# Windowed attention with latent memory and a ternary FFN on eight cores: ScalarE's tanh and latent copy ahead of the exponentials, and the order of the projection groups on TensorE

## The chip, the cores and the metric

One Trainium2 chip, all 8 cores. Each core computes two of the 16 sequences by itself; the cores exchange nothing. The time is the device time of the slowest core in microseconds. A profile shows one execution, on its slowest core (core 4 here).

## What is computed

One layer of a model on x of 16 x 2048 x 1024 (float32), in two halves, each followed by a sum with its input and a layer norm without weights:

```python
x = layernorm(x + attention(x))
x = layernorm(x + ffn(x))
```

Attention has 16 heads of 64 with a window of the 128 tokens before each token, and beside it a remote branch: x is averaged over chunks of 32 tokens into 64 latents, 4 heads of 64 attend to the latents of earlier chunks, and a gate mixes both.

```python
q, k, v = split(x @ qkv_w + qkv_b)
local   = softmax(q k^T / 8, only 0 < dist <= 128) v         # 16 heads
rk, rv  = split(mean_over_32_tokens(x) @ rkv_w + rkv_b)
lat_out = softmax(rq rk^T / 8, earlier chunks only) rv       # rq = x @ rq_w, 4 heads
remote  = lat_out @ rout_w + rout_b
gate    = sigmoid(local @ gl_w + remote_h @ gr_w)            # per head
out     = (gate * local + (1 - gate) * remote) @ out_w + out_b
```

The FFN is silu(gate) * up with 4096 inner channels, weights rounded to -1, 0, 1 times a scale and activations rounded to 8 bits per token.

## The kernel before

**Units and steps.** A core's 4096 tokens are cut into 16 units of 256 (`NU`), and each unit has 8 steps `j`: a step is the local attention of four heads for 128 tokens, so there are 128 steps with scores (`NS`). The steps are a software pipeline over all engines. In step s TensorE computes the scores of s (`t_scores`, L512 to L519, into PSUM banks 0 and 1), transposes the probabilities of s - 2 (`t_trans`, L529, bank 2) and multiplies those of s - 3 with the values (`t_pv`, L547, bank 3). VectorE masks and takes the maximum of s (`v_max`, L864 and L867) and normalizes s - 3 (`v_nrm`, L878 and L886). ScalarE copies the transposed probabilities of s - 2 out (`a_pt`, L1370) and computes the four exponentials of s (`a_exp`, L1362). GpSimd masks s - 2 (`g_sel`, L1569 and L1571). `t_scores` of s waits for the exponentials of s - 1, since the banks are the same: the round of scores, maximum, exponentials, next scores is the shortest that a step can be.

**Filler groups.** Behind these three, TensorE does in each step some of the other matmul groups of the neighbouring units, as the list `FILL` has them: `q`, `k`, `v` (projections of the next unit, L452 and L463; four groups each), `rq`, `rkv` (L474, L486, L490), `x` (transposes of the input two units ahead), `ls`, `at`, `lpv` (the latent attention: L567 and L571, L581, L590), `r` (remote output, L602), `lt` (transposes of the local output, L556), `g` (the gate, L614 and L615) and `o` (output projection, L624 and L627). An entry is (kind, part, offset of its unit). All of them share banks 4 to 7 in turn: group n writes bank 4 + n mod 4 and, before it does, waits for the copy-out of group n - 4 (`fill_before`, `t_bank`). Which instruction that is stands in `LEAVES`: ScalarE for `q` (L1351), `at` (L1391), `lpv` (L1398), `lt` (L1378), `x` (L1343) and `g`, whose copy-out is the tanh (L1404); VectorE for `k` (L895), `v` (L905), `rq` (L928), `rkv` (L940, L944), `r` (L978), `ls` (L957, L959) and `o` (L1017).

```python
n = fill_number(kind, part, u) - 4        # fill_before
```

**The mix.** For each quarter of a unit's channels the gate's tanh and GpSimd's difference d = local - remote (`g_diff`, L1544, four in step 4) go into VectorE's `v_mix` (L988, L991). `t_o` needs all four mixes of its unit.

**Orders by hand.** Every engine runs its own program in order; the orders are written out per step in `tensor_attention`, `vector_attention`, `scalar_attention`, `gpsimd_attention` and `sync_attention`, and must fit `FILL`. Beside all this the FFN's weights are prepared in the attention phase. In steps 0 to 47 the absolute values of 96 slabs are summed (`v_p1` on VectorE, L1022, in even steps; `a_p1` on ScalarE, L1412). From step 52 on the slabs come again and are rounded (`g_p2` on GpSimd, L1554; `a_p2` on ScalarE, L1419) and stored on ScalarE's DMA queue (`a_tape`, L1425), four in three steps. SyncE loads the slabs. The FFN follows when attention is done, and its code is the same in both kernels.

## Time and profile before

| | |
|---|---|
| time, median of 3 runs | 2458.67 us (2389.76 to 2530.65) |
| the profiled execution | 2387.58 us |
| its span on the slowest core (core 4) | 2386.0 us (the eight: 2368.1 to 2386.0) |
| busy: TensorE / VectorE / ScalarE / GpSimd | 2139.2 / 1684.6 / 758.6 / 448.2 us |
| mean granted TensorE clock of core 4 | 0.959 |

Busy times are sums of an engine's instructions over the whole span; a busy TensorE is not one at its peak, as its matmuls overlap. The granted clock is given in parts of 2.4 GHz. The attention phase with its weights' preparation takes the first 900 us or so, the FFN the rest. In the rows, L12 is line 12 of the kernel before, xN the number of instructions merged in one row, and what stands in brackets behind a row is how long its engine stood idle ahead of it and what released it.

### The profile page before, as it was taken

The numbers are of one execution on the slowest core, as the hardware profiler recorded it, in microseconds if no ns is written. First come the engines' busy times: TensorE is split into PE (matmuls) and PEld (weight loads), VectorE is DVE, ScalarE is ACT, GpSimd is POOL, SyncE is SP. The second block draws the span as 40 slices with busy tenths as digits, with TensorE's granted clock in tenths as the row PEclk, the third lists the DMA queues.
The fourth block names the chain that finished last, engine by engine and source line by source line (L and its number), as shares of the span: only waits on it lengthen the run. The fifth ranks groups of instructions, "written<-read, shape, count | busy, mean of one in ns | idle before, by whom it ended". The sixth has DMA issues, their size and how long they took to land.

```text
span 2386.0 us, 42432 instructions; the slowest of 8 cores (2368.1 to 2386.0 us)
## 1 busy us (share of the span) xinstructions
PE 2139.2 (90%) x13474; PEld 1151.5 (48%) x13474; DVE 1684.6 (71%) x2862; ACT 758.6 (32%) x1474; POOL 448.2 (19%) x576
## 2 busy tenths in 40 slices
PE   3788888989999965498999999999999999999997
PEld 2456655656666642144444444444444444444443
DVE  3778787877877784466885875875866866828864
ACT  1466665666667661121210210211201201201100
POOL 1033332555555561000000000000000000000001
PEclk9899999999999987699999999999999999999998
DMA  9866665455666542322243332332332332322312
GB/s 286 219 195 203 196 213 185 139 182 169 192 191 194 190 154 102 144 92 106 89 163 121 132 133 97 126 140 106 133 135 98 141 140 89 124 73 105 124 71 106
DMA packets 91685, 345.76 MB, mean 145 GB/s; under 512 B 10704, under 2 KB 23376, under 8 KB 77136
## 3 DMA queue, kind: packets, MB, share of 16 engines
q1 hardware_dynamic: 63504, 285.83, 35.0%
q10 hardware_dynamic: 23040, 46.15, 5.1%
q0 software_dynamic: 4928, 11.08, 2.9%
q8 instruction: 117, 1.92, 0.3%
q14 instruction: 96, 0.79, 0.1%
HBM read 291.18 MB, written 62.91 MB: 148 GB/s over the span
## 4 chain that ended last, share of the span: by engine, by line
PE 71%; DVE 7%; ACT 5%; issue 5%; DVEq 5%; DMA 5%; ACTq 1%; POOL 0%; SPq 0%; POOLq 0%
PE ps L748 32%; PE ps L797 19%; PE ps L452 6%; PE ps L627 4%; DMA slab<-tff 2%; PE ps L463 2%; ACT P L1362 2%; DVEq L990 1%; DVE pm L1225 1%; DVEq L866 1%; PE ps L529 1%; DVEq L1226 1%; ACT qT L1351 1%; PE ps L547 1%; PE ps L474 1%
## 5 line engine op out<-in xcount | busy, mean ns | idle before, releaser
L748 PE MATMUL ps<-xqT,ring 128*128 128x512 bf16 x4096 | 895.6, 380 | 9.2 <-DVE inner L1199 7.8
L748 PEld LDWEIGHTS ps<-xqT,ring 128*128 128x128 fp8e4 x4096 | 399.7, 98 | 491.2 <-issue 20.1
L1498 ACT ACTIVATE sg<-ps,mcols 128x512 f32<-128x512 f32 x256 | 175.9, 687 | 1061.4 <-PE ps L748 995.4
L797 PE MATMUL ps<-ring,q 128*128 128x512 fp8e4 x2048 | 445.4, 379 | 1.6 <-ACT xqT L1480 1.6
L797 PEld LDWEIGHTS ps<-ring,q 128*128 128x128 bf16 x2048 | 200.0, 98 | 241.4 <-issue 4.3
L1199 DVE TENSOR_TENSOR inner<-sg,ps 128x512 f32<-128x512 f32 x256 | 175.3, 685 | 183.2 <-PE ps L748 181.2
L1225 DVE TENSOR_REDUCE pm<-inner 128x512 f32<-128x2048 f32 x56 | 206.3, 3685 | 2.7 <-DVE inner L1199 2.4
L1362 ACT ACTIVATE P<-ps,nmax 128x128 bf16<-128x128 f32 x512 | 146.2, 374 | 146.4 <-DVE nmax L867 146.0
L1174 DVE TENSOR_TENSOR qt<-inner,sxbc 128x512 f32<-128x512 f32 x256 | 175.5, 686 | 3.8
L452 PE MATMUL ps<-xhT,wk 128*128 128x256 bf16 x1024 | 137.5, 297 | 39.2 <-ACT th L1404 33.7
L1184 DVE TENSOR_SCALAR q<-qt 128x512 bf16<-128x512 f32 x256 | 107.8, 421 | 89.1 <-PE ps L797 89.0
L1608 POOL TENSOR_TENSOR ors<-omv,cols 128x1 f32<-128x1 f32 x32 | 13.1, 410 | 790.4 <-DVE omv L1283 790.4
L1569 POOL TENSOR_SCALAR_AFFINE_SELECT PTm<-PT 128x512 bf16<-128x512 bf16 x120 | 78.7, 656 | 366.6 <-ACT PT L1370 366.4
L452 PEld LDWEIGHTS ps<-xhT,wk 128*128 128x128 bf16 x1024 | 106.8, 106 | 66.2 <-issue 46.5
L627 PE MATMUL ps<-wo,mixT 128*128 128x512 bf16 x512 | 125.3, 389 | 7.3 <-DVE mixT L991 7.1
L452 PE MATMUL ps<-xhT,wq 128*128 128x256 bf16 x1024 | 125.8, 282 | 3.1 <-DVE vT L905 1.8
L463 PE MATMUL ps<-wv,xhT 128*128 128x512 bf16 x512 | 119.5, 383 | 9.9 <-DVE wv L845 9.4
L1608 POOL TENSOR_TENSOR yrs<-ymv,cols 128x1 f32<-128x1 f32 x32 | 7.0, 219 | 594.8 <-DVE ymv L1125 594.8
L1554 POOL TENSOR_SCALAR slab<-slab,mcols 128x1024 f32<-128x1024 f32 x96 | 110.9, 1160 | 16.4 <-DMA slab<-tff 16.1
L452 PEld LDWEIGHTS ps<-xhT,wq 128*128 128x128 bf16 x1024 | 101.1, 101 | 20.3 <-issue 3.7
L1419 ACT ACTIVATE slab<-slab,cols 128x1024 fp8e4<-128x1024 f32 x96 | 109.9, 1179 | 0.0
L1370 ACT ACTIVATE PT<-ps 128x512 bf16<-128x512 bf16 x128 | 76.7, 599 | 86.4 <-PE ps L529 85.6
(151 smaller groups left out, 2490.2 us busy)
## 6 DMA issues: line engine op xcount, KB each, us to landing
slab<-tff SPq DMA_DIRECT2D x192, 512.0 KB, 5.4
ring<-tape SPq DMA_DIRECT2D x96, 1024.0 KB, 4.7
res<-xin SPq DMA_DIRECT2D x32, 512.0 KB, 5.2
y1d<-res SPq DMA_DIRECT2D x32, 512.0 KB, 6.3
ys<-y1d SPq DMA_DIRECT2D x32, 512.0 KB, 7.0
y1nd<-ys ACTq DMA_DIRECT2D x32, 512.0 KB, 2.9
yb<-y1nd SPq DMA_DIRECT2D x32, 512.0 KB, 6.8
yout<-yb ACTq DMA_DIRECT2D x32, 512.0 KB, 2.7
```

Of the source, the lines that this page charges most:

```text
L452: mm = e.matmul(pf(bk, j * 256, (j + 1) * 256), w[:, (och * 8 + k) * 128:(och * 8 + k + 1) * 128], xh(u, k), start=(k == 0), stop=(k == 7))
L463: mm = e.matmul(pf(bk), xh(u, k, g * 128, (g + 1) * 128), A("wv")[:, k * 1024 + h * 512:k * 1024 + (h + 1) * 512], start=(k == 0), stop=(k ...
L627: mm = e.matmul(pf(bk), A("mixT")[:, c * 256 + g * 128:c * 256 + (g + 1) * 128], A("wo")[:, c * 1024 + h * 512:c * 1024 + (h + 1) * 512], ...
L748: mm = e.matmul(pf(bs + og % 4), seg[:, ((og % 8) * 8 + k) * 128:((og % 8) * 8 + k + 1) * 128], A("xqT")[:, (i % 2) * 4096 + k * 512:(i % ...
L797: mm = e.matmul(pf(bk + t), A("q2")[:, kk * 512 + t * 128:kk * 512 + (t + 1) * 128], seg[:, (kk % 16) * 512:(kk % 16 + 1) * 512], start=(k ...
L1174: e.tensor_tensor(A("qt")[:, (c % 2) * 512:(c % 2 + 1) * 512], A("inner")[:, c * 512:(c + 1) * 512], A("sxbc"), ALU.mult).then_inc(sm["v_q ...
L1199: e.tensor_tensor(A("inner")[:, c * 512:(c + 1) * 512], A("sg")[:, (c % 2) * 512:(c % 2 + 1) * 512], pf(bank_s(i) + (2 * c + 1) % 4), ALU. ...
L1225: e.tensor_reduce(A("pm"), src, AX.X, ALU.max, apply_absolute_value=True)
L1362: op = e.activation(A("P")[:, o:o + 128], pf(n // 2, n % 2 * 128, n % 2 * 128 + 128), AF.Exp, bias=A("nmax")[:, (s % 2) * 4 + n:(s % 2) * ...
L1419: e.activation(A("slab8")[:, (k % 4) * 1024:(k % 4 + 1) * 1024], A("slab")[:, (k % 4) * 1024:(k % 4 + 1) * 1024], AF.Sign, bias=A("cols")[ ...
L1498: e.activation(A("sg")[:, (c % 2) * 512:(c % 2 + 1) * 512], pf(bank_s(i) + (2 * c) % 4), AF.Silu, scale=A("mcols")[:, 0:1]).then_inc(sm["a ...
L1554: e.tensor_scalar(w, w, A("mcols")[:, mcol:mcol + 1], MAGIC, ALU.mult, ALU.add).then_inc(sm["g_p2"], 1)
```

## The change

On TensorE the order of the filler groups moves: the latent product `lpv` comes ahead of the query groups of step 1, which are now three; every key group comes ahead of where it was, k0 in step 2, k1 in step 3, k2 and k3 in step 4; value groups likewise, so that step 7 has none. On VectorE the copy-outs of keys and values follow, and in step 5 mix 2 comes ahead of the value copies. On ScalarE the latent copy `a_lpv` (step 1) and the four tanh `a_th` (step 4) come ahead of the exponentials of their step, and the query copies 1 to 3 all follow in step 1. No instruction is added or removed, and no DMA is moved in its order.

The bank waits that change by this are: lpv waits for o2 (before q0), q1 for o3 (o2), q2 for q0 (o3), r0 for lpv, r1 for q1, r2 for q2 (q1, q2, lpv), k0 for r1 (rkv), lt1 for r2, ls for r3, rq for rkv (r1, r2, r3), k1 for k0 (g0), g3 for k1 (k0), k2 for g0 (g1), k3 for g1 (g2), x0 for g2 (g3), x1 for g3 (k1). What v0 to v3, o0 to o3, lt0, q0 and q3, r3, at, g0 to g2 wait for stays, and so does rkv on r0.

```diff
--- before.py
+++ after.py
@@ -47,13 +47,13 @@
 
 
 FILL = [[("o", 2, -2), ("o", 3, -2), ("q", 0, 1), ("at", 0, -1)],
-        [("q", 1, 1), ("q", 2, 1), ("lpv", 0, -1)],
-        [("q", 3, 1), ("r", 0, -1), ("r", 1, -1), ("r", 2, -1), ("r", 3, -1), ("rkv", 0, 0)],
-        [("lt", 1, -1), ("ls", 0, 0), ("rq", 0, 1), ("k", 0, 1)],
-        [("g", 0, -1), ("g", 1, -1), ("g", 2, -1), ("g", 3, -1), ("k", 1, 1), ("k", 2, 1)],
-        [("k", 3, 1), ("x", 0, 2), ("x", 1, 2), ("v", 0, 1)],
-        [("v", 1, 1), ("v", 2, 1)],
-        [("v", 3, 1), ("o", 0, -1), ("o", 1, -1), ("lt", 0, 0)]]
+        [("lpv", 0, -1), ("q", 1, 1), ("q", 2, 1), ("q", 3, 1)],
+        [("r", 0, -1), ("r", 1, -1), ("r", 2, -1), ("r", 3, -1), ("rkv", 0, 0), ("k", 0, 1)],
+        [("lt", 1, -1), ("ls", 0, 0), ("rq", 0, 1), ("k", 1, 1)],
+        [("g", 0, -1), ("g", 1, -1), ("g", 2, -1), ("g", 3, -1), ("k", 2, 1), ("k", 3, 1)],
+        [("x", 0, 2), ("x", 1, 2), ("v", 0, 1), ("v", 1, 1)],
+        [("v", 2, 1), ("v", 3, 1)],
+        [("o", 0, -1), ("o", 1, -1), ("lt", 0, 0)]]
 FLAT = [f for fs in FILL for f in fs]
 NF = len(FLAT)
 
@@ -662,19 +662,20 @@
                     if old:
                         t_at(e, v - 1)
                 if j == 1:
+                    if old:
+                        t_lpv(e, v - 1)
                     if new:
                         t_qk(e, "q", v + 1, 1)
                         t_qk(e, "q", v + 1, 2)
-                    if old:
-                        t_lpv(e, v - 1)
+                        t_qk(e, "q", v + 1, 3)
                 if j == 2:
-                    if new:
-                        t_qk(e, "q", v + 1, 3)
                     if old:
                         for i in range(4):
                             t_r(e, v - 1, i)
                     if now:
                         t_rkv(e, v)
+                    if new:
+                        t_qk(e, "k", v + 1, 0)
                 if j == 3:
                     if old:
                         t_lt(e, v - 1, 1)
@@ -682,28 +683,25 @@
                         t_ls(e, v)
                     if new:
                         t_rq(e, v + 1)
-                        t_qk(e, "k", v + 1, 0)
+                        t_qk(e, "k", v + 1, 1)
                 if j == 4:
                     if old:
                         for i in range(4):
                             t_g(e, v - 1, i)
                     if new:
-                        t_qk(e, "k", v + 1, 1)
                         t_qk(e, "k", v + 1, 2)
+                        t_qk(e, "k", v + 1, 3)
                 if j == 5:
-                    if new:
-                        t_qk(e, "k", v + 1, 3)
                     if v + 2 < NU:
                         t_x(e, v + 2, 0)
                         t_x(e, v + 2, 1)
                     if new:
                         t_v(e, v + 1, 0)
+                        t_v(e, v + 1, 1)
                 if j == 6 and new:
-                    t_v(e, v + 1, 1)
                     t_v(e, v + 1, 2)
+                    t_v(e, v + 1, 3)
                 if j == 7:
-                    if new:
-                        t_v(e, v + 1, 3)
                     if old:
                         t_o(e, v - 1, 0)
                         t_o(e, v - 1, 1)
@@ -1069,42 +1067,41 @@
                             v_r(e, v - 1, i)
                     if now:
                         v_rkv(e, v)
+                    if new:
+                        v_k(e, v + 1, 0)
                 if j == 3:
                     if now:
                         v_lsub(e, v)
                     if new:
                         v_rq(e, v + 1)
-                        v_k(e, v + 1, 0)
+                        v_k(e, v + 1, 1)
                 if j == 4:
                     if old:
                         v_mix(e, v - 1, 0)
                     if new:
-                        v_k(e, v + 1, 1)
+                        v_k(e, v + 1, 2)
                     if old:
                         v_mix(e, v - 1, 1)
                     if new:
-                        v_k(e, v + 1, 2)
+                        v_k(e, v + 1, 3)
                 if j == 5:
-                    if new:
-                        v_k(e, v + 1, 3)
                     if v == -1:
                         for n in range(9, len(STAGED)):
                             v_cast(e, n)
+                    if old:
+                        v_mix(e, v - 1, 2)
                     if new:
                         v_v(e, v + 1, 0)
-                    if old:
-                        v_mix(e, v - 1, 2)
+                        v_v(e, v + 1, 1)
                 if j == 6:
                     if old:
                         v_mix(e, v - 1, 3)
                     if new:
-                        v_v(e, v + 1, 1)
                         v_v(e, v + 1, 2)
+                        v_v(e, v + 1, 3)
                 if j == 7:
                     if now:
                         v_lp(e, v)
-                    if new:
-                        v_v(e, v + 1, 3)
                     if old:
                         v_y1(e, v - 1, 0)
                         v_y1(e, v - 1, 1)
@@ -1435,6 +1432,11 @@
                 s = 8 * v + j
                 if 0 <= s - 2 < NS:
                     a_pt(e, s - 2)
+                if j == 1 and old:
+                    a_lpv(e, v - 1)
+                if j == 4 and old:
+                    for i in range(4):
+                        a_th(e, v - 1, i)
                 if 0 <= s < NS:
                     a_exp(e, s)
                 if j == 0:
@@ -1442,22 +1444,13 @@
                         a_q(e, v + 1, 0)
                     if old:
                         a_at(e, v - 1)
-                if j == 1:
-                    if new:
-                        a_q(e, v + 1, 1)
-                        a_q(e, v + 1, 2)
-                    if old:
-                        a_lpv(e, v - 1)
-                if j == 2 and new:
-                    a_q(e, v + 1, 3)
+                if j == 1 and new:
+                    for i in range(1, 4):
+                        a_q(e, v + 1, i)
                 if j == 3 and old:
                     a_lt(e, v - 1, 1)
-                if j == 4:
-                    if now:
-                        a_lexp(e, v)
-                    if old:
-                        for i in range(4):
-                            a_th(e, v - 1, i)
+                if j == 4 and now:
+                    a_lexp(e, v)
                 if j == 5 and v + 2 < NU:
                     a_x(e, v + 2, 0)
                     a_x(e, v + 2, 1)
```

## Rows read from the trace of the kernel before

**Rows 1.** Windows by phase: microseconds, busy time (instructions) by engine, granted clock, DMA.
```profile
395.60:860.70 465.10, 421.07 (x3927) 286.61 (x3925) 367.03 (x770) 302.15 (x621) 255.62 (x282) 0.97 0.56 177
```

**Rows 2.** TensorE's waits, 120 to 860.7: us in total, times, longest.
```profile
PE ps L452 <- ACT th L1404: 33.7, 14, 3.0
PE ps L602 <- ACT qT L1351: 21.4, 13, 2.6
```

**Rows 3.** Timeline of TensorE, steps 4 to 8 of one unit: start, length, engine, line.
```profile
629.00 0.39 PE L512 MATMUL ps<-kT,qT 64*128 64x256 bf16 x4
...
633.94 5.32 PE L452 MATMUL ps<-xhT,wk 128*128 128x256 bf16 x32 [2.25 <-ACT th L1404]
639.19 0.39 PE L512 MATMUL ps<-kT,qT 64*128 64x256 bf16 x4
...
640.00 1.91 PE L452 MATMUL ps<-xhT,wk 128*128 128x256 bf16 x16
...
644.46 0.39 PE L512 MATMUL ps<-kT,qT 64*128 64x256 bf16 x4
...
649.56 0.40 PE L512 MATMUL ps<-kT,qT 64*128 64x256 bf16 x4 [0.68 <-ACT P L1362]
...
657.03 0.39 PE L512 MATMUL ps<-kT,qT 64*128 64x256 bf16 x4
```

**Rows 4.** Windows round the wait for the first tanh, columns as in rows 1.
```profile
629.00:634.00 5.00, 2.75 (x26) 1.37 (x26) 3.05 (x8) 4.04 (x10) 3.31 (x5) 1.00 0.72 243
634.00:637.20 3.20, 3.20 (x18) 2.35 (x19) 2.42 (x2) 2.10 (x4) 3.20 (x3) 0.56 0.03 6
637.20:639.20 2.00, 2.00 (x18) 1.49 (x16) 1.89 (x2) 0.00 (x0) 2.00 (x3) 0.85 0.76 252
```

**Rows 5.** Timeline of all engines, step 4 of the same unit: ScalarE and GpSimd.
```profile
631.46 1.14 ACT L1362 ACTIVATE P<-ps,nmax 128x128 bf16<-128x128 f32 x4 [0.71 <-DVE nmax L867]
...
632.13 5.38 POOL L1544 TENSOR_TENSOR d<-localT,hr 128x512 f32<-128x512 bf16 x4
...
632.99 2.07 ACT L1404 ACTIVATE th<-ps 128x512 bf16<-128x512 f32 x4
```

**Rows 6.** Timeline of VectorE, steps 4 and 5 of the same unit.
```profile
633.70 1.23 DVE L988 SCALAR_TENSOR_TENSOR d<-th,d 128x512 f32<-128x512 bf16 x1 [1.81 <-ACT th L1404]
...
637.25 0.69 DVE L895 TENSOR_TENSOR kT<-ps,bcols 128x512 bf16<-128x512 f32 x1 [0.75 <-PE ps L452]
...
641.19 0.75 DVE L864 COPY_PREDICATED ps<-newer,ps 128x256 f32<-128x256 uint8 x2
...
644.63 0.70 DVE L905 TENSOR_TENSOR vT<-ps,bv 128x512 bf16<-128x512 f32 x1 [0.74 <-PE ps L463]
```

**Rows 7.** Timeline of all engines in a unit of the first phase.
```profile
263.19 1.49 DVE L988 SCALAR_TENSOR_TENSOR d<-th,d 128x512 f32<-128x512 bf16 x1 [2.42 <-POOL d L1544]
...
270.21 0.75 DVE L864 COPY_PREDICATED ps<-newer,ps 128x256 f32<-128x256 uint8 x2
...
273.16 0.39 PE L512 MATMUL ps<-kT,qT 64*128 64x256 bf16 x4
```

**Rows 8.** Line L988, first half of a mix: ns shortest, median, longest.
```profile
L988 DVE SCALAR_TENSOR_TENSOR d<-th,d x64: 680/953/2721, 152.8 to 927.6; 128x512 f32<-128x512 bf16 x64
```

**Rows 9.** Timeline of all engines, steps 1 and 2 of a unit.
```profile
663.78 0.39 PE L512 MATMUL ps<-kT,qT 64*128 64x256 bf16 x4
...
664.45 0.60 ACT L1391 ACTIVATE lattnT<-ps 128x512 bf16<-128x512 bf16 x1
...
668.78 0.40 PE L512 MATMUL ps<-kT,qT 64*128 64x256 bf16 x4 [0.32 <-ACT P L1362]
...
672.07 1.89 DVE L978 SCALAR_TENSOR_TENSOR hr<-ps,bcols 128x512 bf16<-128x512 f32 x3 [0.41 <-PE ps L602]
...
674.11 0.60 PE L602 MATMUL ps<-latoT,wrout 128*128 128x256 bf16 x4 [1.27 <-ACT qT L1351]
...
675.89 0.39 PE L512 MATMUL ps<-kT,qT 64*128 64x256 bf16 x4
```

## The prediction, made before the kernel was run

> **What bounds the kernel now.** I read the windows by phase first. In 395.60 to 860.70 us, the part with all eight steps of nine units, TensorE is busy for 421 of 465 us at a granted clock of 0.97, VectorE for 367 [rows 1]. So TensorE leads, but VectorE is only 54 us behind it: taking waits out of TensorE can win tens of us at most before VectorE is next. Everything after 1000 us is the FFN, which the change leaves alone; what the attention phase wins or loses moves it as a block.
>
> Second, TensorE's waits from 120 to 860.70 us. The largest is the one that the change is aimed at: matmuls of L452 wait for the tanh (L1404), 33.7 us in 14 times. Then L602 waits for the query copy (L1351), 21.4 us in 13 times [rows 2].
>
> Third, the clock. In the unit of 629 us TensorE stands 2.25 us until the first tanh is done [rows 3]. The granted clock is 1.00 until 634, then 0.56 until 637.20 and 0.85 until 639.20 [rows 4]: the engine had been idle from 631.7 and was put on 1.2 GHz while it ran again. 32 matmuls then take 5.32 us where a group of 16 takes 1.91 at 2.4 GHz [rows 3], so the fall costs about 1.7 us more.
>
> **Step 4: the tanh ahead of the exponentials.** All times of this part are for that unit, step 4 of which starts with the scores at 629.00 [rows 3]. Each filler group shares four PSUM banks in turn and waits for the copy-out of the group four places earlier. Before, k1 and k2 wait for tanh 0 and 1; after, k2 and k3 do, at the same distance. The gate matmuls end near 631.7 (633.94 less the wait). The tanh, 2.07 us for four [rows 5], then follow them one by one, since nothing but the PT copy stands ahead of them on ScalarE, so the wait (2.25 us) and the clock fall (1.7 us) go and step 5 starts near 635.2 instead of 639.19. The last tanh is done near 632.5, and the exponentials behind it, 1.14 us for four [rows 5], near 633.7. The two key groups cover them by 1.5 us; without this cover every us that they are late is one of TensorE's.
>
> What is late next is VectorE. Its two mixes of step 4 need the tanh and GpSimd's difference d. GpSimd starts its four d at 632.13 and takes 5.38 us, 1.34 each, so the first is there at 633.5 [rows 5]. VectorE's first mix started at 633.70 [rows 6]: the early tanh lets it start 0.2 us sooner and no more. From there VectorE has mix, key copy, mix, key copy (a copy 0.69 us; a mix 2.8, from 633.70 to the 636.5 at which the next wait begins, and 2.6, from 637.94 to 641.19 less a copy [rows 6]), and its 0.75 us wait for the key group goes too. So the maximum of step 5 starts at about 640.2 instead of 641.19 [rows 6]. From the start of a maximum to the next scores the shortest path is maximum, exponentials, scores: 2.95 us, seen at 270.21 to 273.16 [rows 7]. Step 6 starts at 643.15 where it was 644.46 [rows 3]: of the 4 us won in step 4, 1.3 us arrive, and the rest turns into idle time of TensorE ahead of v1 (its bank was k3's) and of the scores of step 6.
>
> The length of a mix is not fixed: its first half takes 0.68 us at its shortest, 0.95 at the median and 2.72 us at its longest [rows 8]; here it took 1.23 beside GpSimd's d [rows 6]. The Trainium skill (SBUF — State Buffer, section Who interferes with whom) states that a VectorE instruction with two SBUF inputs and a GpSimd one that reads SBUF exclude each other, and that issue order decides who blocks. That speaks against the change, and the trace agrees: an earlier tanh only puts the mix beside d as before. If the mixes ran at 0.7 us per instruction instead, step 6 would start 2.6 us sooner and late units would win 2.6 us more.
>
> **Steps 5 to 7: one value group fewer at the end.** Steps 5 and 6 hold as many groups and copies as before (k3 has become v1; v1, v2 have become v2, v3). VectorE's 0.74 us wait for v0 in step 5 [rows 6] goes, since the mix now stands ahead of v0. Step 7 started at 649.56 after 0.68 us of waiting for the exponentials [rows 3], so it hangs on VectorE; it comes forward by 1.0 + 0.74, to 647.8. Step 7 then loses v3, which is about 1.75 us of issue (a group's 1.91 us less the overlap with the next), and its copy. It might wait 0.3 us for the last mix, which v3 used to cover. It ends at 653.5 instead of 657.03 [rows 3]: 3.5 us won.
>
> **Steps 1 and 2: the group comes back.** Step 1 gets a third query group and the latent product ahead of them. It took 663.78 to 668.78, 5.0 us, of which 0.32 was waiting for exponentials [rows 9]. The latent product needs lattnT, which ScalarE finishes at 665.05; TensorE would be free for it at 664.58. It used to have two query groups ahead of it and now has none: 0.5 us of wait, with q1 to q3 queued behind. Step 1 changes by +1.75 + 0.5 - 0.32 = +1.9 us. The early latent copy on ScalarE is free: product and copy are done about 1 us after lattnT, near 666.1, and the exponentials (1.14 us) have until 668.78 to release the next scores.
>
> Step 2 swaps q3 for k0, so its work stays the same, and r3 no longer waits for q3's copy (1.27 us at 674.11). But the reading of r0 by VectorE now decides: rkv takes r0's bank, and VectorE, with its maximum and normalization first, could do hr 0 at 671.66 at the earliest (it did it at 672.07 after 0.41 us of idling) [rows 9]. That is 2.9 us into the step, done at 3.6, where TensorE is through with r3 at 2.6: a new wait of 0.95 us. Step 2 changes by -0.3. Step 3 keeps its length with k1 for k0. The unit of 629 us: -3.5 + 1.9 - 0.3 = **-1.9 us**.
>
> **An early unit** (GpSimd has no weights to round, VectorE and ScalarE have sums of weights). Here the first mix at 263.19 waited 2.42 us for d, not for the tanh, and the maximum of step 5 started at 270.21, the scores of step 6 at 273.16 exactly on the shortest path [rows 7]. The tanh ahead wins nothing: step 6 stays. Steps 6 and 7 win 0.3 and 1.75 us, say 2.05. Step 1 loses 2.25 (no exponential wait to remove). Step 2's wait for the query copy goes up to 2.6 us [rows 2]; I take 2.2, less the new 0.95. Sum -1.05 us.
>
> **The sum.** Five early units at 1.05 make 5.3 us. Nine late ones: 1.9 where the clock had fallen, less where it had not, since the key group ended 1.7 us sooner there and VectorE did not wait for it; I take 1.4, 12.6 us. Against this 1.5 us for the last unit with scores, in which no filler covers the exponentials behind the tanh. The moved copies on VectorE cost nothing in themselves: the same instructions, each still behind its group. No DMA issue changes its place; the tape stores on ScalarE's queue come behind the same exponentials. Total -16.4 us. The profiled execution took 2387.58 us with a span of 2386.0; 2387.6 - 16.4 = **2371 us**, 0.7% less. The runs shown have their median 71 us above the profiled execution (2389.76 to 2530.65), which is no part of this sum: the same 0.7% off that median is 2442, and the range must take this in.
>
> **Unknown costs.** The new wait for lattnT: from 0.1 us (only the semaphore) to 1.1 (a round of exponentials ahead of it), over 14 units -6 to +8 us round my 0.5. The new idle time ahead of step 6, up to 2.5 us in two pieces: nothing if the clock holds, 1.7 us of slowing in a unit if it falls as at 634, of which some 1 us would reach step 7: 0 to +14 us. The mixes: 1.4 us each if they fall beside nothing, 3 if fully beside GpSimd: -23 to +5 us over the late units.
>
> **Rivals.** (a) The waits simply vanish. All of 33.7 + 21.4 us and the clock falls behind them, some 14 times 1.7: 79 us, 2309 us. The Trainium skill (TensorE: Matmul & The Clock Gate, section What's actually happening) says that activity releases the throttle; by it the second part of this would come by itself once the waits are gone. For it: these waits are on TensorE, the busiest engine. Against it: step 6 of the early unit started on VectorE's path to within 0.01 us. 8%. (b) The mixes get out of GpSimd's way, since units are shorter and the two engines shift against each other: 9 x 2.6 us on top of mine, 2348 us. For it: the spread of its times [rows 8]; against it: the mix waits for d itself. 10%. (c) Slower: the latent product with nothing ahead of it stalls step 1, and three query groups stand behind it. Gain and loss cancel at another 1.2 us of wait per unit, thus 1.7 in all. If ScalarE comes to lattnT later by two rounds of exponentials (2 x 1.14 us), the wait is 2.8 us, the balance +1.1 to +1.2 us in 14 units: 2404 us. Against it: ScalarE reached lattnT right behind the query copy at 664.45. 6%. (d) The new idle time before step 6 brings the clock fall back each unit, nothing is left of the late gain: 2385 us, 16%. Mine has 60%.
>
> Two per cent, 48 us, is about what a measurement of this kernel can tell from no change. Below 2340 lie (a) and the deepest third of (b): faster 0.11. Slower 0.05: (c) where it costs 3 us a unit and more, or together with (d). Within: 0.84. The range reaches from 2337, which leaves out (a) and the deepest third of (b), to 2444, the displaced median with its gain; in executions like the profiled one it would end at 2404.
>
> **What would show it.** Right: the tanh wait gone from L452, step 4 under 6.5 us, granted clock 1.00 behind it; a new wait ahead of v1 (L463, for kT) and of the scores of step 6; L590 waiting for lattnT near 0.5 us; L486 waiting for hr near 0.9 us; units about 1 to 2 us shorter. I am wrong if mixes get clearly shorter (then faster), if L590's wait passes 1.7 us, or if the clock falls in step 6 of most units.

## The result: 0.2% faster, and the profile after

The changed kernel takes 0.9984 times the time of the kernel before (95% interval 0.9976 to 0.9991), medians 2387.55 and 2391.58 us of 20 runs each. That is 3.8 us where 16.4 were forecast: the sign was right and the size four times too large. Both figures of the kernel before (the 2458.67 us at the head and this one) are of the same program; runs that one die's lower clock had disturbed pull the first up, and the ratio leaves such runs out.

The page of the changed kernel begins so (its trace lacks 150 matmul records, 88 of them of L746, so that TensorE's sum is a little low). Its line numbers are lower than those of the kernel before: by 2 on VectorE, 3 on ScalarE and 7 on GpSimd.

```profile
span 2383.4 us, 42282 instructions; the slowest of 8 cores (2374.7 to 2383.4 us)
...
PE 2123.9 (89%) x13324; PEld 1142.2 (48%) x13474; DVE 1687.6 (71%) x2862; ACT 760.5 (32%) x1474; POOL 453.1 (19%) x576
```

The window of the nine units with rounding, from the scores of step 48 to those of step 120 (columns as in [rows 1], which it answers to):

```profile
391.60:858.50 466.90, 413.49 (x3889) 281.21 (x3926) 372.31 (x770) 302.83 (x621) 256.42 (x282) 0.99 0.56 178
```

It is 466.9 us long where it was 465.1. The granted clock has risen from 0.97 to 0.99, and TensorE's waits have changed their names. This is the view that answers to [rows 2] (us in total, times, longest):

```profile
PE ps L512 <- ACT P L1359: 27.8, 26, 2.3
PE ps L463 <- DVE kT L893: 19.3, 22, 1.3
PE ps L486 <- DVE hr L976: 14.2, 13, 1.5
PE ps L452 <- ACT th L1401: 6.5, 6, 1.3
PE ps L590 <- ACT lattnT L1388: 6.1, 14, 0.6
PE ps L627 <- DVE mixT L989: 5.6, 3, 3.5
```

The tanh wait fell from 33.7 to 6.5 us and the query wait (21.4 us) is gone, but 19.3 us for the key copy, 14.2 for the remote copy, 6.1 for lattnT, 5.6 for a mix and 11.9 more for the exponentials have come. What left adds up to 48.6 us. What came, less the 0.5 us that the key copy had before, is 56.6 us, part of it in time that the lower clock had taken before.

The unit that answers to [rows 3] and [rows 6] has its step 4 at 629.34. TensorE first:

```profile
629.34 0.39 PE L512 MATMUL ps<-kT,qT 64*128 64x256 bf16 x4
...
631.87 3.66 PE L452 MATMUL ps<-xhT,wk 128*128 128x256 bf16 x32
635.46 0.39 PE L512 MATMUL ps<-kT,qT 64*128 64x256 bf16 x4
...
637.81 1.67 PE L463 MATMUL ps<-wv,xhT 128*128 128x512 bf16 x7 [0.49 <-DVE kT L893]
640.68 1.89 PE L463 MATMUL ps<-wv,xhT 128*128 128x512 bf16 x8 [1.20 <-DVE kT L893]
643.39 0.40 PE L512 MATMUL ps<-kT,qT 64*128 64x256 bf16 x4 [0.83 <-ACT P L1359]
...
648.81 0.40 PE L512 MATMUL ps<-kT,qT 64*128 64x256 bf16 x4 [0.89 <-ACT P L1359]
...
650.20 0.40 PE L547 MATMUL ps<-vT,PTm 128*128 128x65 bf16 x8 [0.67 <-DVE vT L903]
...
654.87 0.39 PE L512 MATMUL ps<-kT,qT 64*128 64x256 bf16 x4
```

Then the tanh, GpSimd's differences and the exponentials of its step 4, which answer to [rows 5]:

```profile
630.98 2.06 ACT L1401 ACTIVATE th<-ps 128x512 bf16<-128x512 f32 x4
...
632.47 5.39 POOL L1537 TENSOR_TENSOR d<-localT,hr 128x512 f32<-128x512 bf16 x4
...
632.89 1.18 ACT L1359 ACTIVATE P<-ps,nmax 128x128 bf16<-128x128 f32 x4
```

and VectorE:

```profile
633.79 1.49 DVE L986 SCALAR_TENSOR_TENSOR d<-th,d 128x512 f32<-128x512 bf16 x1 [1.56 <-POOL d L1537]
635.36 1.49 DVE L989 SCALAR_TENSOR_TENSOR mixT<-hr,d 128x512 bf16<-128x512 bf16 x1
...
640.45 0.74 DVE L862 COPY_PREDICATED ps<-newer,ps 128x256 f32<-128x256 uint8 x2
...
642.46 1.26 DVE L986 SCALAR_TENSOR_TENSOR d<-th,d 128x512 f32<-128x512 bf16 x1
...
645.61 0.75 DVE L862 COPY_PREDICATED ps<-newer,ps 128x256 f32<-128x256 uint8 x2
```

Step 4 is 6.12 us long (10.19 before), the two key groups run at full speed (3.66 us, was 5.32). The first mix waits 1.56 us for GpSimd's difference and starts 4.45 us into the step (4.70 before): the bound named in the forecast, to be seen by the name in the bracket. The maximum of step 5 starts 11.11 us into the step (forecast 11.2), the scores of step 6 at 14.05 (forecast 14.15), 2.94 us behind it. From there the forecast fails: step 7 comes at 19.47 instead of 18.8 and step 8 at 25.53 instead of 24.5. Mix 2 took 1.26 us in its first half, where the kernel before took 0.68; GpSimd's rounding (L1547) ran beside it from 642.08 to 643.19. In step 7 the value products waited another 0.67 us. Even so this unit won 2.5 us in steps 4 to 7, of the 3.5 forecast. The granted clock was 1.00 in each of the steps 4 to 7, so rival (d), the clock falling in the new idle time, is out here, and 0.99 over the nine units speaks against it there.

In a unit of the first phase, against [rows 7], the start of step 6 has not moved, as forecast: step 4 is shorter and step 5 longer by as much (table below), the first mix waits for d (2.79 us), and the scores of step 6 follow the maximum of step 5 by 2.94 us.

```profile
263.41 1.12 DVE L986 SCALAR_TENSOR_TENSOR d<-th,d 128x512 f32<-128x512 bf16 x1 [2.79 <-POOL d L1537]
...
270.33 0.74 DVE L862 COPY_PREDICATED ps<-newer,ps 128x256 f32<-128x256 uint8 x2
...
273.27 0.58 PE L512 MATMUL ps<-kT,qT 64*128 64x256 bf16 x4 [1.96 <-ACT P L1359]
```

Steps 1 and 2 of the same unit ([rows 9] show those of the unit after): the latent product waits 0.44 us for lattnT (forecast 0.5), rkv 1.02 us for the first remote copy (forecast 0.95).

```profile
611.63 0.38 PE L590 MATMUL ps<-lattnT,rvbd 128*128 128x256 bf16 x2 [0.44 <-ACT lattnT L1388]
...
620.00 2.47 DVE L976 SCALAR_TENSOR_TENSOR hr<-ps,bcols 128x512 bf16<-128x512 f32 x4
...
620.94 1.03 PE L486 MATMUL ps<-wrv,poolT 128*128 128x256 bf16 x8 [1.02 <-DVE hr L976]
```

### The profile page after: what moved, and what is told of

It is laid out like the page before. It is cut to its first block, busy times and chain, and to the rows that moved or that the text cites. A ratio compares the mean times of both kernels' runs of the same rounds, so it can differ in the third digit from the quotient of the medians.

```text
span 2383.4 us, 42282 instructions; the slowest of 8 cores (2374.7 to 2383.4 us)
## 1 busy us (share of the span) xinstructions
PE 2123.9 (89%) x13324; PEld 1142.2 (48%) x13474; DVE 1687.6 (71%) x2862; ACT 760.5 (32%) x1474; POOL 453.1 (19%) x576
## 4 chain that ended last, share of the span: by engine, by line
PE 72%; DVE 8%; DVEq 6%; issue 5%; DMA 4%; ACT 3%; POOL 1%; SPq 0%; ACTq 0%; POOLq 0%
PE ps L746 32%; PE ps L795 19%; PE ps L452 7%; PE ps L627 5%; DVEq L988 2%; DMA slab<-tff 2%; DVE d L986 2%; DVEq L864 1%; PE ps L602 1%; DVE pm L1222 1%; PE ps L474 1%; PE ps L463 1%; PE ps L529 1%; PE ps L512 1%; DVEq L1223 1%
## 5 line engine op out<-in xcount | busy, mean ns | idle before, releaser
L746 PE MATMUL ps<-xqT,ring 128*128 128x512 bf16 x4008 | 889.2, 380 | 14.3 <-DVE inner L1196 7.8
L746 PEld LDWEIGHTS ps<-xqT,ring 128*128 128x128 fp8e4 x4096 | 399.5, 98 | 491.4 <-issue 20.0
L1562 POOL TENSOR_SCALAR_AFFINE_SELECT PTm<-PT 128x512 bf16<-128x512 bf16 x120 | 83.6, 697 | 374.4 <-ACT PT L1367 374.4
L463 PE MATMUL ps<-wv,xhT 128*128 128x512 bf16 x496 | 121.1, 395 | 25.5 <-DVE kT L893 19.3
L452 PE MATMUL ps<-xhT,wk 128*128 128x256 bf16 x1024 | 123.5, 278 | 15.9 <-DVE kT L893 6.9
L627 PE MATMUL ps<-wo,mixT 128*128 128x512 bf16 x497 | 124.4, 392 | 12.9 <-DVE mixT L989 11.7
L452 PE MATMUL ps<-xhT,wq 128*128 128x256 bf16 x1024 | 122.1, 280 | 6.2 <-DVE vT L903 4.9
L452 PEld LDWEIGHTS ps<-xhT,wk 128*128 128x128 bf16 x1024 | 100.1, 99 | 34.7 <-issue 21.3
L452 PEld LDWEIGHTS ps<-xhT,wq 128*128 128x128 bf16 x1024 | 101.3, 100 | 25.2 <-issue 7.3
L1547 POOL TENSOR_SCALAR slab<-slab,mcols 128x1024 f32<-128x1024 f32 x96 | 112.0, 1173 | 2.9 <-DMA slab<-tff 2.3
L862 DVE COPY_PREDICATED ps<-newer,ps 128x256 f32<-128x256 uint8 x256 | 96.7, 422 | 5.5 <-issue 0.5
```

What stands on the lines that cost most here:

```text
L452: mm = e.matmul(pf(bk, j * 256, (j + 1) * 256), w[:, (och * 8 + k) * 128:(och * 8 + k + 1) * 128], xh(u, k), start=(k == 0), stop=(k == 7))
L463: mm = e.matmul(pf(bk), xh(u, k, g * 128, (g + 1) * 128), A("wv")[:, k * 1024 + h * 512:k * 1024 + (h + 1) * 512], start=(k == 0), stop=(k ...
L627: mm = e.matmul(pf(bk), A("mixT")[:, c * 256 + g * 128:c * 256 + (g + 1) * 128], A("wo")[:, c * 1024 + h * 512:c * 1024 + (h + 1) * 512], ...
L746: mm = e.matmul(pf(bs + og % 4), seg[:, ((og % 8) * 8 + k) * 128:((og % 8) * 8 + k + 1) * 128], A("xqT")[:, (i % 2) * 4096 + k * 512:(i % ...
L1547: e.tensor_scalar(w, w, A("mcols")[:, mcol:mcol + 1], MAGIC, ALU.mult, ALU.add).then_inc(sm["g_p2"], 1)
```

## Where the time went, phase by phase

These are starts of scores, read from the traces and averaged over the eight cores, in us:

| from the scores of step ... | before | after | difference | forecast |
|---|---|---|---|---|
| start to 0 | 69.3 | 71.8 | +2.5 | 0 |
| 0 to 8 (first unit) | 50.0 | 51.7 | +1.7 | 0 |
| 8 to 48 (five units with sums) | 273.3 | 265.8 | -7.4 | -5.3 |
| 48 to 120 (nine units, most with rounding) | 463.9 | 465.8 | +2.0 | -12.6 |
| 120 to 127 | 38.1 | 38.3 | +0.2 | +1.5 |
| 127 to the end | 1484.4 | 1485.8 | +1.4 | 0 |

The profile's mean over cores comes out at +0.3 us, its slowest core at -2.6, the timed runs at -3.8; single executions scatter that much, and each row of the table comes from one. The miss has two parts: the nine late units (14.6 us) and the program's start up to step 8 (4.2 us here). The experiments were made for these two, and for the mechanism of steps 4 to 6 on which the forecast stood. By step, averaged over the cores and over units 6 to 14 (the last two rows: units 1 to 5); the numbers in brackets are those of the experiments below:

| step | 0 | 1 | 2 | 3 | 4 | 5 | 6 | 7 | sum |
|---|---|---|---|---|---|---|---|---|---|
| before | 6.74 | 4.74 | 7.43 | 5.30 | 9.49 | 5.37 | 5.02 | 7.44 | 51.5 |
| after | 6.74 | 7.00 | 7.37 | 5.26 | 6.27 | 7.73 | 5.09 | 6.29 | 51.8 |
| tanh only (1) | 6.74 | 4.75 | 7.54 | 5.30 | 6.30 | 7.75 | 4.96 | 7.28 | 50.6 |
| order only (2) | 6.74 | 6.99 | 7.45 | 5.26 | 9.08 | 5.42 | 5.00 | 6.57 | 52.5 |
| differences first (3) | 6.74 | 6.99 | 7.38 | 5.26 | 6.28 | 5.73 | 5.08 | 6.47 | 49.9 |
| three moves (7) | 6.74 | 6.35 | 6.42 | 5.27 | 6.30 | 7.05 | 4.77 | 5.89 | 48.8 |
| two differences first (9) | 6.74 | 6.36 | 6.36 | 5.27 | 6.30 | 5.86 | 5.34 | 6.94 | 49.2 |
| after, short rounding (8) | 6.74 | 7.00 | 7.41 | 5.26 | 6.28 | 7.01 | 4.93 | 5.55 | 50.2 |
| before, short rounding (12) | 6.74 | 4.74 | 7.52 | 5.30 | 9.54 | 5.21 | 5.07 | 7.02 | 51.2 |
| before, early units | 6.35 | 5.12 | 8.46 | 5.39 | 10.73 | 5.44 | 5.54 | 7.64 | 54.7 |
| after, early units | 6.40 | 7.05 | 6.86 | 5.28 | 7.66 | 8.61 | 5.84 | 5.46 | 53.2 |

## The experiments

Each ratio is to the kernel before, run on the same chip. The experiments ran on three chips, 1 to 4 and 12 on one, 5 to 8 on another, 9 to 11 on a third.

**1. The tanh alone.** In scalar_attention of the kernel before:

```diff
+                if j == 4 and old:
+                    for i in range(4):
+                        a_th(e, v - 1, i)
                 if 0 <= s < NS:
                     a_exp(e, s)
...
-                    if old:
-                        for i in range(4):
-                            a_th(e, v - 1, i)
```

> The kernel before with one part of the change: the four tanh ahead of the exponentials of step 4; groups, latent copy and everything else in their old places. Theory A (VectorE, held by GpSimd's differences and by mixes that run beside GpSimd, sets the start of step 6; moved groups cost their full TensorE time where they land): the wait of L452 for the tanh is gone, late units win about 1.3 us each (9 x 1.3), early ones nothing; nothing is lost in steps 1 and 2. About 12 us faster than before, ratio 0.995, which would be better than the whole change (0.9984). Theory B (the waits on TensorE simply vanish, its stall plus clock fall): 33.7 + 24 us, ratio 0.976.

Measured 0.9966 (0.9953 to 0.9980): 8 us, twice the whole change. Its late units win 0.92 us each in the table where 1.3 were expected, early ones 0.18. TensorE's waits show where 33.7 us of tanh wait went:

```profile
PE ps L512 <- ACT P L1362: 31.1, 30, 2.1
PE ps L463 <- DVE kT L895: 22.8, 14, 2.8
PE ps L602 <- ACT qT L1351: 21.2, 13, 2.6
```

The key copy's bank (22.8 us) and the exponentials (31.1 us, were 15.9 in the same kind of view of the kernel before) have taken it over. Theory B, that the waits vanish (0.976), is out.

**2. The order alone.** The changed kernel with tanh and latent copy behind the exponentials again:

```diff
-                if j == 1 and old:
-                    a_lpv(e, v - 1)
-                if j == 4 and old:
-                    for i in range(4):
-                        a_th(e, v - 1, i)
                 if 0 <= s < NS:
                     a_exp(e, s)
+                if j == 1 and old:
+                    a_lpv(e, v - 1)
...
                 if j == 4 and now:
                     a_lexp(e, v)
+                if j == 4 and old:
+                    for i in range(4):
+                        a_th(e, v - 1, i)
```

> The changed kernel with ScalarE's two moves undone (tanh behind the exponentials and the latent softmax, latent copy behind the exponentials of step 1); the new order of groups stays. Theory A: early units as in the changed kernel but for nothing (the tanh never decided there), about -1 to -1.5 us; late units +0.5 us, since a group costs 2.2 us in steps 1 and 2 and gives about 1.8 back in step 7. Ratio to before 0.998 to 1.001. Theory B: the order removes the query wait, 21 us and more, ratio 0.990.

Measured 1.0012 (1.0002 to 1.0021), 3 us slower, just past the far end of theory A. By the tables its late units lose 0.96 us each (0.5 expected) and its early ones win 1.9 (1 to 1.5 expected). TensorE waits for the tanh as before:

```profile
PE ps L452 <- ACT th L1401: 33.4, 14, 2.9
```

So the two halves of the change pull against each other: -8 and +3 us, where the whole is -3.8.

**3. GpSimd's differences ahead of its select**, in the changed kernel. This tests the bound itself: the start of the first mix.

```diff
-                if 0 <= s - 2 < NS:
-                    g_sel(e, s - 2)
                 if j == 4 and old:
                     for i in range(4):
                         g_diff(e, v - 1, i)
+                if 0 <= s - 2 < NS:
+                    g_sel(e, s - 2)
```

> The changed kernel, and on GpSimd in step 4 the four differences (L1544 of the kernel before) ahead of the select of that step instead of behind it. Theory A: the first difference is done near 1.5 us into the step instead of 4.4, the first mix starts behind VectorE's normalization near 2.7, the scores of step 6 come about 1.7 us sooner in every one of 14 units: 22 us faster than the changed kernel, ratio to before 0.989. Rival C (VectorE's sum of work or ScalarE sets the units, not the start of the mix): the first mix starts sooner but units keep their length within 0.3 us, ratio 0.997 to 0.999. Rival D: the later select delays the products with the values in step 5 and the kernel is slower than the changed one.

Measured 0.9844 (0.9831 to 0.9857): 37 us faster than before, about 33 faster than the changed kernel, from swapping two GpSimd tasks. TensorE itself reads none of the differences, and in the changed kernel its list of waits has none for the select. Lines of VectorE, core 4, nine late units: the mixes' wait for d (11.7 us there, below) has become 0.1 us in all.

```profile
L986 DVE SCALAR_TENSOR_TENSOR d<-th,d 128x512 f32<-128x512 bf16 x36 | 34.3, 952 | 0.1
```

Early units got shorter by 3.0 us each and late ones by 1.8: the first mix had started 6.1 us into step 4 in the early ones and 4.4 in the late ones, and now starts at 3.9 and 3.0. The early units are why the size exceeded the expected 22 us (1.7 us for each of 14 units). The theory stands, C and D are out.

**4. The latent product behind the first query group.**

```diff
-        [("lpv", 0, -1), ("q", 1, 1), ("q", 2, 1), ("q", 3, 1)],
+        [("q", 1, 1), ("lpv", 0, -1), ("q", 2, 1), ("q", 3, 1)],
```

(and the same order in tensor_attention).

> The changed kernel with the latent product behind the first query group of step 1 instead of ahead of it (list, and TensorE). Theory A: L590's wait for lattnT (6.1 us in 14 times in the changed kernel) is covered and nothing takes its place, 6 us faster than the changed kernel, ratio to before 0.996. Rival: the latent copy on ScalarE, 1.7 us later and ahead of the exponentials, holds these up, and the gain is lost: ratio 0.998 to 1.000.

Measured 0.9954 (0.9941 to 0.9967), 7 us faster than the changed kernel: step 1 is 6.35 us in late units instead of 7.00. The wait for lattnT was real and is gone from TensorE's list; little took its place (steps 2 and 7 are 0.05 and 0.12 us longer).

**5. The old order with three moves**: experiment 1, GpSimd's part of experiment 3, and

```diff
+                if j == 2 and new:
+                    a_q(e, v + 1, 3)
                 if 0 <= s < NS:
                     a_exp(e, s)
...
-                if j == 2 and new:
-                    a_q(e, v + 1, 3)
```

> The kernel before in its old order of groups, with three moves: the tanh ahead of the exponentials of step 4 (as in the first experiment), the copy of the fourth query group ahead of the exponentials of step 2, and GpSimd's four differences ahead of its select in step 4. Theory A (the start of the first mix, that is the later of tanh and difference, sets steps 4 to 6; moving groups was worth nothing): 8 us by the tanh, some 34 by the differences, and of the query wait (21.4 us in 13 times) about 15: 57 us faster than before, ratio 0.976. Theory B' (the order of groups is needed for the gain of the differences, since k3 and value groups then wait less): 0.985 or slower.

Measured 0.9883 (0.9869 to 0.9898), 28 us where 57 were expected: theory A missed here, and the figure is one that theory B' allowed. TensorE's waits name the reason:

```profile
PE ps L547 <- POOL PTm L1570: 19.7, 7, 4.2
PE ps L602 <- ACT qT L1351: 8.6, 10, 1.6
```

With the differences first, the select is late by the four of them, and in some units step 5's value products wait for it (up to 4.2 us). In late units step 5 is 8.49 us long, against 5.73 in experiment 3. The new order as a whole was thus worth something once the differences came first; which of its pieces covers the select was not tried, so the reason that B' gives is not shown.

**6. The differences first, without the early tanh.** The edit of experiment 3 on the kernel before.

> The kernel before with only GpSimd's four differences ahead of its select in step 4; tanh, latent copy and groups as before. Theory A (the first mix needs both, and the tanh was there 0.2 to 0.7 us after the difference in late units, ahead of it by 0.7 us in early ones): late units win only by mixes that lie less beside GpSimd, 0 to 1 us; early ones about 1 us less the rest of the tanh wait on TensorE. 3 to 10 us faster, ratio 0.996 to 0.999: far less than the 34 us that the same edit won behind the early tanh. Rival C (the differences alone are the bound, the tanh plays no part): 34 us as there, ratio 0.986.

Measured 0.9985 (0.9975 to 0.9994): 3.6 us, where the same edit behind the early tanh won some 33. The first half of the mix in late units now waits for the tanh alone:

```profile
L988 DVE SCALAR_TENSOR_TENSOR d<-th,d 128x512 f32<-128x512 bf16 x36 | 36.4, 1010 | 15.5 <-ACT th L1404 15.5
```

Tanh and differences are two gates of one instruction. Opening one won 8 us and opening the other 3.6. Opening both won 28 in the old order, with an earlier query copy beside them (experiment 5), and 37 in the new one. This is the clearest result of the study.

**7. The new order with three moves**: experiments 3 and 4 together, and k0 at the head of step 2.

```diff
-        [("r", 0, -1), ("r", 1, -1), ("r", 2, -1), ("r", 3, -1), ("rkv", 0, 0), ("k", 0, 1)],
+        [("k", 0, 1), ("r", 0, -1), ("r", 1, -1), ("r", 2, -1), ("r", 3, -1), ("rkv", 0, 0)],
```

> The changed kernel with three moves: GpSimd's differences ahead of its select in step 4, the latent product behind the first query group of step 1, and the first key group at the head of step 2, ahead of the remote groups, on TensorE and VectorE. Theory A: -34 us for the differences, -6 for the wait for lattnT, and of the wait of L486 for hr (14.2 us in 13 times) -10, since the key group now covers it: 50 us faster than the changed kernel, ratio to before 0.977. Rival: the wait of L486 was hidden by VectorE's next maximum anyway, and the last gain is 0: 0.981.

Measured 0.9790 (0.9777 to 0.9803), 50 us faster than before and 46 than the changed kernel. Step 2 fell from 7.38 us (6.86 in early units) to 6.42 (5.76): the wait of L486 was on the path. The select's wait showed up here too, and step 5 of late units is 7.05 us long against 5.73 in experiment 3:

```profile
PE ps L512 <- ACT P L1360: 26.1, 27, 2.5
PE ps L547 <- POOL PTm L1565: 18.0, 6, 4.2
```

**8. GpSimd's rounding cut short**, in the changed kernel. The kernel leaves out the rounding of all but 8 of 1024 columns of each FFN weight slab; every wait stays.

```diff
+        w = w[:, 0:8]
         e.tensor_scalar(w, w, A("mcols")[:, mcol:mcol + 1], MAGIC, ALU.mult, ALU.add).then_inc(
```

> The changed kernel with GpSimd's rounding step of the FFN weights (1024 columns a slab) cut to 8 columns: the rounding of the other columns is left out, everything else stays, waits too. Theory A: mixes of late units no longer run beside GpSimd's rounding, the single wait of 3.5 us for a mix of 4.09 us is gone, late units are as short as with the mixes at 0.7 us in steps 5 and 6: about 1 us a unit over 9 units and the 3.5 us, 12 us faster than the changed kernel, ratio 0.993. Rival: GpSimd's rounding is off the path and the mixes stay as long beside the differences alone: ratio 0.998.

Measured 0.9918 (0.9904 to 0.9931), 16 us faster than the changed kernel. The nine late units take 451.7 us instead of 465.8, 14.2 less, and the early ones keep their 53.2 us each. The two halves of a mix in the changed kernel, nine late units of core 4 (busy us, mean ns):

```profile
L989 DVE SCALAR_TENSOR_TENSOR mixT<-hr,d 128x512 bf16<-128x512 bf16 x36 | 45.9, 1274 | 2.7
...
L986 DVE SCALAR_TENSOR_TENSOR d<-th,d 128x512 f32<-128x512 bf16 x36 | 38.9, 1081 | 12.5 <-POOL d L1537 11.7 <-ACT th L1401 0.8
```

and in this kernel:

```profile
L986 DVE SCALAR_TENSOR_TENSOR d<-th,d 128x512 f32<-128x512 bf16 x36 | 36.0, 1000 | 12.5 <-POOL d L1537 11.7 <-ACT th L1401 0.8
L989 DVE SCALAR_TENSOR_TENSOR mixT<-hr,d 128x512 bf16<-128x512 bf16 x36 | 33.4, 927 | 2.7
```

The first row of the changed kernel holds one instruction that took 4.09 us, in step 79:

```profile
593.33 4.09 DVE L989 SCALAR_TENSOR_TENSOR mixT<-hr,d 128x512 bf16<-128x512 bf16 x1
...
593.48 2.21 POOL L1547 TENSOR_SCALAR slab<-slab,mcols 128x1024 f32<-128x1024 f32 x2
...
595.65 0.63 POOL L1562 TENSOR_SCALAR_AFFINE_SELECT PTm<-PT 128x512 bf16<-128x512 bf16 x1
596.25 0.62 POOL L1564 TENSOR_SCALAR_AFFINE_SELECT PTm<-PT 128x512 bf16<-128x512 bf16 x1
...
597.57 3.56 PE L627 MATMUL ps<-wo,mixT 128*128 128x512 bf16 x8 [3.47 <-DVE mixT L989]
```

VectorE's second half of mix 3 started 0.15 us ahead of GpSimd's rounding and ended only after two roundings and two selects had gone by without a gap. TensorE waited 3.47 us, and the eight output matmuls after it ran for 3.56 us, where eight take 1.89 at full clock (650.66), with a granted clock of 0.54 from 597.5 to 601.2. Seven of the eight cores show a mix of 4.09 us in this step, and their step 79 takes 10.1 to 10.4 us; the eighth, without it, takes 5.3. In experiment 8 no core has one. The kernel before has the same instruction of 4.09 us in step 79 on four cores, and there step 79 takes 8.6 to 8.7 us instead of 7.2: with v3 ahead of the output product the same accident cost 1.5 us, without v3 it costs 5. Four cores of the kernel before have it in step 103 as well. In the mean of the cores it costs the changed kernel 4.3 us and the kernel before about 1.4. The forecast had named this cover of the last mix and put its loss at 0.3 us. Whether it happens is a matter of timing: experiments 2, 3, 4 and 10 have it in step 79 on seven or eight cores, experiments 1, 5 and 7 on none.

**12. The same cut in the kernel before**, which shows whose cost this is.

> The kernel before with GpSimd's rounding step cut to 8 of 1024 columns, as in the eighth experiment on the changed kernel (the rounding of the other columns is left out). It tells whether the 14 us that the nine late units won there are a cost of this change or of both kernels. Theory E (the change moved the mixes further into GpSimd's rounding): the kernel before wins clearly less by the same edit, 3 to 7 us, ratio 0.997 to 0.999, since its TensorE still waits for the tanh. Rival F (both orders pay the same for mixes beside the rounding): 14 us or more, ratio 0.994 or below, and the lost gain lies elsewhere.

Measured 0.9981 (0.9962 to 1.0001). The nine late units take 460.4 us instead of 463.9: 3.5 us less, where the changed kernel won 14.2. These are single executions; the timed runs say the same, about 4.5 us against 16. The size is that of theory E; its reason is not. The mixes of the kernel before, nine late units of core 4:

```profile
L991 DVE SCALAR_TENSOR_TENSOR mixT<-hr,d 128x512 bf16<-128x512 bf16 x36 | 39.3, 1092 | 2.7
L988 DVE SCALAR_TENSOR_TENSOR d<-th,d 128x512 f32<-128x512 bf16 x36 | 38.3, 1063 | 15.9 <-ACT th L1404 12.1 <-POOL d L1544 3.8
```

and with the rounding cut:

```profile
L991 DVE SCALAR_TENSOR_TENSOR mixT<-hr,d 128x512 bf16<-128x512 bf16 x36 | 32.1, 891 | 2.7
...
L988 DVE SCALAR_TENSOR_TENSOR d<-th,d 128x512 f32<-128x512 bf16 x36 | 29.8, 828 | 15.9 <-ACT th L1404 12.1 <-POOL d L1544 3.8
```

They shrink by 39.3 + 38.3 - 32.1 - 29.8 = 15.7 us in all, those of the changed kernel by 45.9 + 38.9 - 33.4 - 36.0 = 15.4. So the change did not move mixes into the rounding on balance: they had lain beside it before, but what they lost there was hidden behind TensorE's waits for the tanh and behind v3. With these gone it counts almost in full (14.2 of 15.4 us, against 3.5 of 15.7). Mix by mix, both halves together, in the mean of the cores and the nine late units (us):

| mix | 0 | 1 | 2 | 3 | sum |
|---|---|---|---|---|---|
| before | 2.63 | 2.27 | 1.37 | 2.55 | 8.8 |
| before, short rounding | 2.61 | 1.54 | 1.37 | 1.43 | 7.0 |
| after | 2.97 | 2.49 | 1.70 | 2.22 | 9.4 |
| after, short rounding | 2.98 | 1.77 | 1.37 | 1.58 | 7.7 |

The rounding costs mix 1 the same 0.7 us in both kernels, but step 5 behind it gets 0.72 us shorter with the cut in the changed kernel and 0.16 in the kernel before. Mix 2 lies beside the rounding only in the changed kernel. Two rivals do not fit: the first mix waits for d as long with the cut as without it (11.7 us), and no other instruction of VectorE gets shorter by more than some 2 us in all. Between the two kernels with short rounding the change wins 8.7 us in these units, with rounding it loses 2.0: **10.7 us of the forecast gain went into mixes held up by GpSimd's rounding, which had been there and had cost little**. More than a quarter of it (4.3 less 1.4 us) is the one instruction of 4.09 us.

**9. Two differences ahead of the select, two behind**, otherwise experiment 7.

```diff
-                if j == 4 and old:
-                    for i in range(4):
+                if j == 4 and old:
+                    for i in range(2):
                         g_diff(e, v - 1, i)
                 if 0 <= s - 2 < NS:
                     g_sel(e, s - 2)
+                if j == 4 and old:
+                    for i in range(2, 4):
+                        g_diff(e, v - 1, i)
```

> The kernel of the seventh experiment (differences ahead of the select, latent product behind q1, k0 at the head of step 2), but only two of GpSimd's four differences ahead of the select of step 4 and two behind it. Theory A: the two mixes of step 4 need the first two alone; the select comes some 2.6 us sooner and the wait of the value products for it (18.0 us in 6 times in that kernel) goes: 10 to 18 us faster than that kernel, ratio to before 0.972 to 0.975. Rival: mix 2 in step 5 then waits for the third difference and all four lie beside more mixes: 0.979 to 0.982.

Measured 0.9798 (0.9785 to 0.9811): no better, the figure that the rival gave. The select's 18.0 us are gone from the list, and its head now reads:

```profile
PE ps L512 <- ACT P L1360: 38.6, 34, 3.1
PE ps L627 <- DVE mixT L990: 8.1, 4, 3.1
```

The waits moved to the exponentials (from 26.1) and to the mixes (from 3.9 us). By step, theory A was right where it was aimed: step 5 of late units fell from 7.05 to 5.86 us, 10.7 us over nine units. What took it back is steps 6 and 7, and above all the accident of experiment 8: a mix of 4.09 us lies in step 79 on all eight cores and in step 103 on seven, where experiment 7 has none, and these two steps are 7.9 us longer in the mean.

**10. The last three casts of staged weights behind the copy of k0**, in the changed kernel. Its start is read from one execution.

```diff
-        for n in range(9):
+        for n in range(6):
             v_cast(e, n)
...
                     if new:
                         v_k(e, v + 1, 0)
+                    if v == -1:
+                        for n in range(6, 9):
+                            v_cast(e, n)
```

> The changed kernel with the last three casts of staged key weights on VectorE behind the copy of k0 instead of ahead of it, at the program's start. In the changed kernel k1 takes the bank of k0, whose copy stands behind these casts: 6.9 us of wait at 50 us, and the first scores at 71.8 us in the mean of the cores instead of 69.3. Theory: this wait is what moved the start; the first scores come near 69.5 to 70, and the rest of the attention phase keeps its length. Rival: the weights' arrival sets the start, 71 to 72 us.

The first scores come at 70.0 us in the mean of the cores and the first unit takes 50.1 us: step 8 comes at 120.1 us, 3.5 us sooner than in the changed kernel. The first row is TensorE's wait in the changed kernel up to 76 us, the second the largest of L452 in this one (2.4 us there). A wait for the casts, which wait for their weights to arrive, has replaced the one for the copy behind the casts.

```profile
PE ps L452 <- DVE kT L893: 6.9, 1, 6.9
```

```profile
PE ps L452 <- DVE wk L843: 6.2, 3, 4.7
```

How much the start costs is less sharp than the 4.2 us of the phase table. Step 8 comes at 119.4 us in the kernel before, but kernels in the old order have it at 119.8 (experiments 1 and 12) and, on another chip, at 122.9 and 122.4 (5 and 6). On one chip the new order is later by 2.5 us (2, 3 and 4 against 1 and 12) and by 2.9 (7 and 8 against 5 and 6); the casts give 3.3 back in experiment 11 against 9.

**11. Experiments 9 and 10 together.**

> The kernel of the ninth experiment together with the casts of the tenth: 2 to 4 us faster than the ninth, ratio to before 0.971 to 0.974.

Measured 0.9787 (0.9769 to 0.9804), within the intervals of experiments 7 and 9 and outside the expected 0.971 to 0.974, which stood on what experiment 9 was to win. The first scores and first unit are 3.3 us shorter than in experiment 9, but the timing cannot tell the two apart. The fastest kernels of the study are 7, 9 and 11, about 2% below the kernel before.

## Why the prediction was right about the bound and wrong about the gain

- **Step 4 on TensorE**: right for late units, 6.1 to 6.3 us in eight of nine, full clock. Wrong as a general statement: in early units it is 7.66 us, since ScalarE's sums stand ahead of the PT copy and the tanh there (from 257.44 to 259.85 us, and the tanh at 260.24), and 6.5 us of the tanh wait remained.
- **VectorE as what is late next**: right. The first mix waits for d, the scores of step 6 follow the maximum by 2.94 us, and in early units the start of step 6 does not move (steps 4 and 5 take 16.2 us before, 16.3 after). Experiments 3 and 6 show it from both sides. Rival (a), that the waits vanish, is out (experiment 1), and so are (b), as the mixes of late units got longer (8.8 to 9.4 us a unit), and (c), as the wait for lattnT is 0.44 us.
- **The Trainium skill's rule on mixes beside GpSimd** (SBUF — State Buffer, Who interferes with whom): the runs agree. With the rounding cut, the second half of a mix falls from 1274 to 927 ns in the mean, in the changed kernel, and the 4.09 us instruction of step 79 spans four of GpSimd's. The Trainium skill states in the same section that issue order decides who blocks. Here the mix is recorded as started 0.15 us ahead and was the one held; which of the two was issued first the trace does not tell.
- **Steps 1 and 2**: the new waits were sized well (0.44 and 1.02 us, 6.1 and 14.2 us in all; forecast 0.5 and 0.95 each). The balance of step 1 was not: the unit that I replayed had 0.32 us of waiting for exponentials in step 1, the mean late unit had next to none, so it lost 2.26 us instead of 1.9, 3.2 us over nine units. Step 2 won 0.06 us instead of 0.3, 2.2 us over nine units: the query wait that left was 1.1 us in the mean of the late units (10.0 us in all) and not 1.27, and the wait for hr that came was 1.0. Step 3 gave 0.4 us back.
- **The term that failed is "nine late ones, 1.4 us each, 12.6 us".** Measured: +2.0 us, a miss of 14.6. The 1.4 are 3.0 us won in steps 4 to 7 less 1.6 lost in steps 1 and 2. In steps 4 to 7 the mean late unit won 1.94 us, 9.5 us too little over nine units. With the rounding cut in both kernels (experiments 8 and 12) it wins 3.07 there, so what is missing is what the mixes lose beside the rounding once TensorE no longer waits for the tanh and v3 no longer covers the last mix. The other 5.0 us are steps 1 to 3, as above. The sum took the mixes at the lengths of the unit that I replayed, and mix 2 at the 1.4 us that it took there; that was its mean in the kernel before too (1.37), but the change moved it beside the rounding (1.70). My bound of 5 us upwards came from the two mixes of step 4 alone, and none was set for mixes 2 and 3.
- **The start was left out of the sum.** I wrote that a moved copy costs nothing "each still behind its group". At the start it does: k1 used to take a bank of the gate, free there, and now takes k0's, whose copy stands behind three casts. In these executions this is 4.2 us, on one and the same chip 2.5 to 2.9; experiments 10 and 11 give 3.5 and 3.3 back.
- The early units won 7.4 us instead of 5.3: step 2 fell by 1.6 us each where 1.25 were forecast, and step 1 lost 1.9 where 2.25 were. In the kernel before the clock had fallen behind the query wait as well (granted clock 0.58 from 248 to 252 us, behind a wait of 2.18 us); in the changed kernel it is 1.00 there. The forecast had no term for this.

## What to carry to other kernels

When a wait is taken away, ask which instruction next needs a second input, and who makes it and when: here one reordering was worth 8 us and another 4, while both together won 28 us in the old order of groups (with one more copy moved) and 37 in the new. Replay more than one unit before a difference is multiplied by the number of units, take the means of all of them for the base, move each instruction beside its new neighbours, and replay the first unit apart, where a bank's previous owner is another. A cost that is already there and hidden, such as VectorE held up by GpSimd, comes to the surface with the wait that hid it: take it into the sum at its mean over all units.

## What the runs showed of the hardware

A VectorE operation with two inputs in SBUF can be held for several GpSimd instructions in a row: 4.09 us for 128x512 where it takes 0.69 alone, in a stretch in which GpSimd ran two roundings (2.21 us) and two selects (0.63 and 0.62 us) without a gap. Between the recorded starts lay 0.15 us, with VectorE's the earlier. Such operations, second halves of the mixes, fell by 0.35 us each in the mean of core 4's late units when GpSimd's rounding was made short.
